# Second FFN in three token groups instead of two, and the gather stage's kernel columns biased on TensorE and copied by ScalarE

### What does this kernel compute?

```python
# 1. gather convolution
kmat = (x @ kernel_w.T + kernel_b).reshape(B, L, 8, 64)    # the kernel columns, 512 per token
...
y = einsum('blhs,blhsd->blhd', take(kmat, bins), gathered) @ out_w.T
# 2. mixture of 8 experts, top 2   3. attention with 16 heads
# 4. the second FFN
logits = xf @ Wg                                           # [2048, 8]
top_w, top_i = top_k(logits, 2); top_w = softmax(top_w)
y[e] = (silu(xf @ W1[e]) * (xf @ W2[e])) @ W3[e]           # hidden 256
out = sum over the two chosen e of top_w * y[e]
```

### Which lines change?

The second FFN's tokens are cut into three groups: tiles 0 to 7, 8 to 11 and 12 to 15 (sequences 0 to 3, 4 and 5, 6 and 7). The middle group is routed in the attention's round 8 (`i == B`), the last among the first blocks of the FFN. There are 53 blocks instead of 46, and a third pair of `xd`, `yd`; the third `xd` is blanked too. In the gather stage the bias of tiles 2 to 15 is added by a second matmul of a row of ones, and ScalarE copies the result instead of VectorE adding. The padded buffer `mxx` moves into the weight slab.

```diff
 # gather stage: ScalarE, TensorE, VectorE
+                def kernels_copied(n):
+                    act.wait_ge(k_mm, n + 1)
+                    if n >= 3:
+                        act.wait_ge(k_dma[n % 3], 16 * (n // 3))
+                    nc.scalar.copy(kst[n % 3][:, :, 0:BINS], turn[:].rearrange("p (h k) -> p h k", h=H0)).then_inc(k_half, 1)
...
                     if n + 1 < NT:
                         ramps(n + 1)
+                    if n + EARLY < NT:
+                        kernels_copied(n + EARLY)
...
                 def projected(n, dst):
-                    nc.tensor.matmul(dst, columns(n), kw_s[:, 0:NK], start=True, stop=True).then_inc(k_mm, 1)
+                    if n < EARLY:
+                        nc.tensor.matmul(dst, columns(n), kw_s[:, 0:NK], start=True, stop=True).then_inc(k_mm, 1)
+                    else:
+                        pe.wait_ge(blank, 1)
+                        nc.tensor.matmul(dst, columns(n), kw_s[:, 0:NK], start=True, stop=False)
+                        nc.tensor.matmul(dst, ones_row[:], kb_s[0:1, 0:NK], start=False, stop=True).then_inc(k_mm, 1)
...
-                    if m is not None:
-                        kernels(m, turn[:])
 # blanking of xd
-                        for g in range(2):
+                        for g in range(3):
 # attention, round 8: TensorE
+                if i == B:
+                    second_turned(nc, pe, routes[1], xs_all, s_ps, ident)
...
+                if i == B:
+                    route_logits(nc, pe, routes[1], s_ps[1], wgs)
...
+                if i == B:
+                    route_prefix(nc, pe, routes[1], s_ps[0], tri)
 # ScalarE, after powers(i - 1, 1)
+                if i == B:
+                    second_root(nc, act, routes[1], 1)
 # VectorE
                 if i == B:
+                    v.wait_ge(pj_used, 6)
+                    second_variances(nc, link, routes[1], xs_all)
                     route_owners(nc, link, routes[0], blk, WROW)
...
+                if i == B:
+                    second_rows(nc, v, link, routes[1], xs_all)
+                    second_columns(nc, v, routes[1], s_ps, 0)
...
+                if i == B:
+                    route_largest(nc, v, link, routes[1], s_ps[1], None)
+                    route_chosen(nc, link, routes[1])
+                    route_counted(nc, v, link, routes[1], it8)
+                    route_ends(nc, v, link, routes[1], s_ps[0])
+                    route_slots(nc, link, routes[1], s_ps[0])
 # second FFN: GpSimd
-            route_scatter(nc, pool, second, xs_all, xd[1], 1)
-            for i in range(plan.pairs_in[0] - 3, plan.pairs_in[0]):
-                pool.wait_ge(eos_out[i % 3], 16 * (i // 3 + 1))
-            route_gather(nc, first, yd[0])
-            for k in range(HALVES):
-                pool.wait_ge(y_ready, k + 1)
-                nc.gpsimd.dma_start(out[...], y[k % 2][:]).then_inc(y_first, 16)
-            for i in range(len(PAIRS) - 3, len(PAIRS)):
-                pool.wait_ge(eos_out[i % 3], 16 * (i // 3 + 1))
-            route_gather(nc, second, yd[1])
+            route_scatter(nc, pool, middle, xs_all, xd[1], 1)
+            route_scatter(nc, pool, second, xs_all, xd[2], 1)
+            for g, R in enumerate(routes):
+                stored(g)
+                route_gather(nc, R, yd[g])
 # ScalarE
-                if j == NB + 18:
+                if j == END[0] + 18:
                     root(first, 2)
+                if j == END[1] + 10:
+                    root(middle, 2)
             root(second, 2)
 # VectorE, after the first group's rows
+                for m in range(middle.n // 2):
+                    if j == END[1] + 6 + 3 * m:
+                        link(route_pair(nc, v, link, middle, xs_all, m))
+                if j == END[1] + 9:
+                    ends(middle)
+                if j == END[1] + 11:
+                    inverse(middle)
+            rows_out(middle, 2)
             for m in range(second.n // 2):
                 link(route_pair(nc, v, link, second, xs_all, m))
             ends(second)
             inverse(second)
-            for k in range(HALVES):
-                rows_out(second, 1, k)
+            rows_out(second, 3)
```

More of the change, by code:

```diff
@@ L101, in signals, with row_signals, __init__ @@
         self.gathered = [sem(f"gathered{tag}{m}") for m in range(self.n // 2)]
+def row_signals(R, sem, tag):
+    (R.turned, R.var_set, R.root_done, R.rows_set, R.cols_set, R.lg_ready, R.dd_set, R.th_done, R.share_set, R.count_set,
+     R.prefix_ready, R.pos_set, R.eb_set, R.scattered) = (
+        sem(f"{k}{tag}") for k in ("turned", "var_set", "root_done", "rows_set", "cols_set", "r_lg_ready", "r_dd_set",
+                                   "r_th_done", "share_set", "count_set", "prefix_ready", "pos_set", "eb_set", "scattered"))
+    R.gathered = [sem(f"gathered{tag}{m}") for m in range(R.n // 2)]
+class SubRoute:
+    def __init__(self, sb, tag, whole, at, n):
+        self.first, self.n = whole.first + at, n
+        self.blocks = (2 * n * P + E * (BS - 1)) // BS
+        self.wide = (self.blocks + 3) // 4 * 4
+        own = slice(at, at + n)
+        self.stats, self.mv, self.vv, self.rs = whole.stats[:, own, :], whole.mv[:, own, :], whole.vv[:, :, own], whole.rs[:, :, own]
+        self.cols = whole.cols[:, at * P:(at + n) * P]
+        self.lg, self.m8, self.i8, self.i8f = (t[:, own, :] for t in (whole.lg, whole.m8, whole.i8, whole.i8f))
+        self.dd, self.th, self.pr, self.hot = whole.dd[:, own, :], whole.th[:, own, :], whole.pr[:, own, :], whole.hot[:, own, :, :]
+        self.slot, self.own, self.posf, self.pos = (
+            whole.slot[:, own, :], whole.own[:, own, :, :], whole.posf[:, own, :], whole.pos[:, own, :])
+        self.count, self.z, self.base = sb(f"r_count{tag}", [P, n + 1, E]), sb(f"r_z{tag}", [P, E]), sb(f"r_base{tag}", [P, E])
+        self.run = sb(f"r_run{tag}", [P, 4, 2 * E])
+        self.past, self.ebf = sb(f"r_past{tag}", [1, self.wide, E]), sb(f"r_ebf{tag}", [1, self.wide])
+        self.eb = sb(f"r_eb{tag}", [1, self.wide], I32)
+        self.got = None
 class Plan:
@@ L655, in _ @@
                     nc.gpsimd.tensor_copy(k[:, :, 2 * BINS - 1:], k[:, :, BINS - 1:BINS]).then_inc(k_out, 1)
-                pool.wait_ge(rows_blank, 32)
+                pool.wait_ge(rows_blank, 48)
                 route_scatter(nc, pool, routes[0], xs_all, xd[0], 2)
@@ L958, in between @@
                     routed(n, place)
-                    i, m = step_at(n, place), kernel_at(n, place)
+                    i = step_at(n, place)
                     if i is not None:
                         chain_step(i)
-                    if m is not None:
-                        kernels(m, turn[:])
                 def fractions(n):
@@ L1080, in finish @@
     wgs = sb("wgs", [P, E])
+    rows1 = [routes[0]] + [SubRoute(sb, f"B{k}", routes[1], k * TC, TC) for k in range(2)]
     mid = top.enter_context(ExitStack())
@@ L1167, in _ @@
             nc.gpsimd.memset(second.run[:], 0.0)
+            for R in rows1[1:]:
+                nc.gpsimd.memset(R.run[:], 0.0)
+                nc.gpsimd.memset(R.count[:, R.n, :], 0.0)
             nc.gpsimd.memset(second.count[:, second.n, :], 0.0).then_inc(zeroed, 1)
@@ L1512, in finish @@
     _, _, sem = alloc(top)
-    for R, tag in zip(routes, "AB"):
-        R.signals(sem, f"1{tag}")
+    routes = rows1
+    for R, tag in zip(routes, "ABC"):
+        row_signals(R, sem, f"1{tag}")
     with ExitStack() as ctx:
@@ L1523, in finish @@
         mx = sb("mx", [P, 2, NH])
-        mxx = sb("mxx", [P, 2, 4, 4, 32])
+        mxx = wslab[:, E * WROW:E * WROW + 1024].rearrange("p (t g s c) -> p t g s c", t=2, g=4, s=4)
         pt = [sb(f"pt{u}", [P, 2, L]) for u in range(8)]
@@ L1587, in _ @@
             nc.gpsimd.tensor_scalar(bv_all[:], bv_all[:], bvc[:], None, ALU.mult).then_inc(va_set, 1)
-            nc.gpsimd.memset(mxx[:].rearrange("p t g s c -> p (t g s c)"), 0.0).then_inc(va_set, 1)
+            nc.gpsimd.memset(wslab[:, E * WROW:E * WROW + 1024], 0.0).then_inc(va_set, 1)
             for u in range(3):
@@ L2061, in _ @@
                 if i == B:
+                    v.wait_ge(pj_used, 6)
+                    second_variances(nc, link, routes[1], xs_all)
                     route_owners(nc, link, routes[0], blk, WROW)
+                if i == B + 1:
+                    route_owners(nc, link, routes[1], blk, WROW)
                 largest(i, 1)
@@ L2136, in finish @@
         started.clear()
-        first, second = routes
+        first, middle, second = routes
         plan = Plan(routes)
-        NB, TOTAL, PAIRS, CHUNKS = plan.nb[0], plan.total, plan.pairs, plan.chunks
+        TOTAL, PAIRS, CHUNKS = plan.total, plan.pairs, plan.chunks
+        END = [sum(plan.nb[:g + 1]) for g in range(3)]
+        STORED = [sum(plan.pairs_in[:g + 1]) for g in range(3)]
         pair_of, chunk_of, at_pair, at_chunk = plan.pair_of, plan.chunk_of, plan.at_pair, plan.at_chunk
```

(74 more changed lines are left out.)

### Where does the old version spend its time?

One profiled execution on the slowest core, in us unless ns is written; L12 is line 12 of the kernel. 1 busy time (PEld: TensorE's weight loads), 2 busy tenths in 40 slices (PEclk: granted clock), 3 DMA queues, 4 the chain that ended last, 5 costly groups with the idle time before them and its releaser, 6 DMA issues. The chain is left out here.

```text
span 733.0 us, 14420 instructions
## 1 busy us (share of the span) xinstructions
PE 515.9 (70%) x5154; PEld 428.6 (58%) x5154; DVE 531.2 (72%) x1202; ACT 411.2 (56%) x901; POOL 229.0 (31%) x223
## 2 busy tenths in 40 slices
PE   4456777558467659999985687868867967998820
PEld 3345665546456548999984354544545537888710
DVE  2998899999999925577563678878887517657624
ACT  5487567777885435666773267666764433333410
POOL 1022111221132833704504773011000260536253
PEclk9566688876766797999997779999988676999965
DMA  8453545754445530323303300000000011334122
GB/s 249 106 137 113 160 127 140 223 139 132 127 136 145 176 107 18 106 58 98 92 28 141 101 1 1 2 2 1 1 2 2 12 47 45 98 107 125 51 83 57
DMA packets 99033, 64.03 MB, mean 87 GB/s; under 512 B 57233, under 2 KB 89618, under 8 KB 98834
## 3 DMA queue, kind: packets, MB, share of 16 engines
q1 hardware_dynamic: 94706, 54.18, 26.0%
q0 software_dynamic: 4256, 8.92, 4.2%
HBM read 40.40 MB, written 22.68 MB: 86 GB/s over the span
## 5 line engine op out<-in xcount | busy, mean ns | idle before, releaser
L1972 DVE TENSOR_REDUCE mx<-s_ps 128x2 f32<-128x512 f32 x128 | 82.3, 685 | 36.3 <-PE s_ps L1656 36.1
L1881 ACT ACTIVATE pt<-st_ps 128x512 f32<-128x512 f32 x128 | 69.8, 600 | 36.5 <-PE st_ps L1666 35.9
L665 ACT ACTIVATE tap<-cst_s,par 128x328 f32<-128x328 f32 x128 | 72.4, 655 | 3.8 <-DVE par L1030 3.8
L653 POOL TENSOR_TENSOR kst<-kst 128x504 f32<-128x504 f32 x16 | 16.4, 1027 | 185.1 <-DVE kst L904 185.1
L1302 ACT ACTIVATE hid<-up,wblk 128x128 f32<-128x128 f32 x184 | 52.7, 373 | 33.4 <-PE up L1210 33.4
L672 ACT ACTIVATE rest<-rest,par 128x264 f32<-128x264 f32 x128 | 53.7, 503 | 31.5 <-DVE rest L977 31.5
L371 POOL DMA_INDIRECT xd<-xs_all,r_posA x32 | 39.0, 1219 | 89.6 <-DVE r_posA L355 80.5
L1656 PE MATMUL s_ps<-kf,qf 32*128 32x256 f32 x256 | 36.5, 365 | 31.7 <-DVE mx L1972 27.4
L2208 PE MATMUL up<-xsT,wblk 128*128 128x128 f32 x368 | 52.4, 290 | 0.0
L1390 DVE COPY wblk<-wslab 128x1156 f32 x46 | 36.6, 802 | 20.9 <-issue 13.2
L1656 PEld LDWEIGHTS s_ps<-kf,qf 32*128 32x128 f32 x256 | 22.6, 212 | 49.7 <-issue 24.6
(11 more groups left out here) (383 smaller groups left out, 1367.7 us busy)
## 6 DMA issues: line engine op xcount, KB each, us to landing
kd<-kst SPq DMA_DIRECT2D x16, 512.0 KB, 2.9
xc<-in_x_coarse SPq DMA_DIRECT2D x16, 512.0 KB, 4.3
yd<-eos SPq DMA_DIRECT2D x44, 128.0 KB, 1.9
xsb<-xd SPq DMA_DIRECT2D x20, 256.0 KB, 3.2
wslab<-in_w SPq DMA_DIRECT2D x8, 578.0 KB, 4.6
dW<-kd SPq DMA_DIRECT2D x16, 256.0 KB, 3.4
wslab<-in_w SPq DMA_DIRECT2D x1, 3072.0 KB, 10.5
xd<-zero_t SPq DMA_DIRECT2D x2, 1472.0 KB, 11.1
```

The lines of the kernel that those rows point to most:

```text
L665: last = nc.scalar.activation(tap[n % 2][:, h, :], cst_s[:], ACT.Relu, bias=par[:, CC, n, h:h + 1], scale=par[:, INV, n, h:h + 1])
L1881: nc.scalar.activation(pt[h % 8][:].rearrange("p t q -> p (t q)"), st_ps[k][:], ACT.Exp, scale=SCALE)\
L1972: nc.vector.tensor_reduce(mx[:, :, h:h + 1], s_ps[k][:].rearrange("p (t k) -> p t k", t=2), AX, ALU.max).then_inc(s_used, 1)
```

### What were the times without the change?

| | before |
|---|---|
| time, median of 3 runs | 733.12 us |
| the profiled execution's own time / its span | 734.83 us / 733.0 us |
| VectorE, TensorE, ScalarE, GpSimd busy | 531.2, 515.9, 411.2, 229.0 us |
| mean granted TensorE clock | 0.819 |

### What was expected?

VectorE was taken to set the pace of the gather stage, over 90% busy until about 240 us. The terms -8.5 + 12.2 - 11 + 5 - 3 + 2 gave -3.3 us, to 729.8 us, between 721 and 737 us.

### What happened to the run time?

The kernel now needs 1.1% less time.

The changed kernel takes 726.91 us (median of 7 runs, 725.45 to 730.38) against 734.03 us for the kernel before on the same chip (7 runs). The ratio is 0.9894, 95% interval 0.9869 to 0.9918. The profiled execution took 727.46 us and its span is 725.6 us. On a second chip the ratio was 0.9886 (0.9852 to 0.9919).

A forecast was written before the change was run, and what follows sets the result against it.

The forecast's parts named there:

- The removed additions: Gather stage: the bias addition leaves VectorE for 14 of 16 tiles, 0.61 us each, so 8.5 us go.
- The copy on ScalarE should be hidden.: Gather stage: ScalarE has about a quarter free and kernel columns are wanted two tiles later, so its copy costs nothing.
- The opening of the second FFN: Start of the second FFN: half as much routing there, so 3 us are taken back.
- Seven more blocks at 1.74 us and a second root at 2 us: Second FFN: seven added blocks cost 12.2 us; a second square root among them costs two table loads, 2 us net.
- Round 8 of the attention: Attention's round 8: the middle group's routing adds two table loads and TensorE work between its scores, estimated 5 us.
- The tail: End of the kernel: 8 gathers instead of 16, 9.9 us less, and a shorter last normalization, 1.1 us: 11 us.
- The way to the other side: Middle routing stalls TensorE, its gathers stall VectorE among last blocks: 8 us more, 738 us; slower by over 0.3%: 0.22.

### Why was the prediction right, and where its terms were off?

The forecast was faster, by 3.3 us, to 729.8 us and between 721 and 737 us; measured were 726.91 us, and by the ratio 0.9894 a gain of 7.8 us, more than twice as much. The main cause is the gather stage alone: with only its half of the change the kernel took 726.3 us where the kernel before took 735.51 us, a ratio of 0.9862 and 9.2 us, while the three token groups alone gave 0.9998 (0.9972 to 1.0025). The forecast had 8.5 us for the gather half and a loss of 5.2 us for the groups. So its direction came from the right half, and what it missed lies in the groups.

- **The removed additions, 14 times 0.61 us, 8.5 us.** VectorE's addition of the bias goes from 14 of the 16 gather tiles. The mechanism was right: VectorE sets the pace of that stage, and the reduction now follows the product by `dW` directly. That the size fits too is in part luck, for three things that the forecast did not have cancel in large part. GpSimd's subtraction no longer runs into the start of VectorE's product into `summed`, which falls from 2.70 to 2.36 us; over 14 tiles that is 4.7 us more. Leaving the subtraction out of the kernel before gave the same 2.36 us and started the last product 4.7 us earlier, which shows the cause. Against it stand two new waits, 3.8 and 2.5 us in the profiled execution. The last product into `summed` started at 247.1 us instead of 253.5, 6.4 us earlier.
- **"The copy on ScalarE should be hidden."** This failed in the first tile. There ScalarE still makes the interpolation weights of the first tiles, its copy starts at 40.84 us, and VectorE waits 3.81 us for a matrix product that shares the bank and stands behind the copy. Over the rest of the stage the copy was hidden. The third group's blanking added waits of 1.0 to 3.5 us for loaded columns. With the copy of that tile put first and the blanking moved to the first FFN both waits vanished, the last product started at 241.5 us instead of 247.1 us, and the ratio was 0.9801.
- **The opening of the second FFN, 3 us to be taken back.** Mis-sized, and the largest miss of the sum: 6.4 us. From the attention's last addition to the ninth block's product the changed kernel takes 24.6 us instead of 31.0. The reason given, half as much routing there, fits: where the middle group was routed among the first blocks too, it took 28.7 us. Some 1.4 us of it is something else: VectorE's wait before the first statistics falls from 1.73 to 0.32 us, and to 0.3 to 0.6 us in all the kernels that route the middle group in round 8. Why is open.
- **Seven more blocks at 1.74 us and a second root at 2 us, 14.2 us.** From the ninth block to the last one the changed kernel takes 12.0 us more, so this was a little too dear. The 1.74 us came from one window of ten microseconds with 46 matmul records; the ten before it hold 54, and forty microseconds of the kernel before hold 197, 1.62 us a block. VectorE had nothing but the blocks' own work in that window too.
- **Round 8 of the attention, +5 us.** The middle group's routing stands there, with a square root that needs two table loads. Measured +6.4 us, the right size, but more than the loads hangs on the root: a copy in its place brought rounds 8 and 9 from 28.2 to 24.4 us, 3.8 us, where two table loads are 2.6 us. TensorE ran in these rounds at a granted clock of 0.50, the lower of its two levels (1.2 GHz), for some 17 us in the changed kernel, 10 us with the copy and 7 us in the kernel before. In the changed kernel the clock fell within 1 us of a wait of 1.6 us for ScalarE. When the root was made on VectorE, without table loads, TensorE waited 1.28 us for later rows, its clock was at 0.50 from then on for 17 us, and the two rounds still took 27.9 us. That these waits made the clock fall is argued and not shown: no run changed a wait and nothing else, a wait of 1.17 us in all four kernels left the clock at 1.00 for some 3 to 6 us more, and with the copy the clock fell with no wait above 0.24 us in the 5 us before. The Trainium skill says in "TensorE: Matmul & The Clock Gate", section "Part 1: The HAM clock gate", that the gate goes by how busy the engine has been; the traces agree in so far as the clock fell within 1 us of the two longer waits, 1.6 and 1.28 us.
- **The tail, -11 us.** Right: 11.4 us. Eight gathers at 0.94 and 0.30 us fewer, and four rows fewer at the end (1.12 us instead of 2.14).
- **The way to the other side**, that the middle group's routing stalls TensorE and its gathers stall VectorE: the first part is in the +6.4 us. Of the second something was seen: with the middle group's sums and all roots and output rows moved behind the last block, the blocks took 94.2 us instead of 98.9, and the tail did not grow. How much of this is the sums and how much the roots was not tried apart.

So, cut at the first product of the blocks, the three groups bought 13.5 us in the tail and the opening and paid 14.0 us in round 8 and the blocks. They do not pay when both versions are mended either: two groups with the gather half, an early copy and late work behind the last block took 715.88 us, a ratio of 0.9740 (0.9708 to 0.9772), and three groups mended alike 717.98 us, 0.9749 (0.9722 to 0.9777).

### What carries over to other kernels?

Price a removed instruction together with what it releases: here a third engine's work moved with it, and that was worth half as much again as the instruction, as long as nothing new waits behind the copy that replaces it. Price added blocks over many blocks and not by one short window, and price the opening to where the blocks run evenly. Work that needs no place in the loop (roots with their table loads, output rows) belongs where an engine waits anyway; moving two more pairs of sums there gained nothing that could be measured. Cutting a token group to shorten the last gather costs padding blocks and one more routing; set both against the tail before it is built.

### What did the runs show of the hardware?

VectorE's product of two SBUF inputs and GpSimd's subtraction hold each other up: the product takes 2.70 us with the subtraction in its start and 2.36 us without, and GpSimd's copy of 8 elements takes 2.33 us behind the product and 0.20 us where it does not meet it. VectorE's reduction of one input took 0.67 us both with the subtraction beside it, in the kernel before, and without it. The Trainium skill says in "SBUF — State Buffer", section "Who interferes with whom", that a VectorE instruction with two SBUF inputs and a GpSimd instruction that reads SBUF exclude each other and that a reduction does not contend; these rows agree with it.

In the attention's last rounds TensorE's granted clock fell from 1.00 to 0.50 within 1 us of a wait of 1.6 us in one kernel and of 1.28 us in another, and stayed there for some 17 us in which TensorE was busy nearly all the time. In a third it fell with no wait above 0.24 us in the 5 us before, and was back at 1.00 after some 10 us. What makes it fall is not shown.
